# Direct taps of the pooled branches: positions (2, 5) in place of (1, 3, 5)

### Which function is being tuned?

```python
def _dyn_branch(x, w, d):
    xp = jnp.pad(x, ((0, 0), (0, 0), (d, d), (d, d)))
    out = jnp.zeros_like(x)
    k = 0
    for dy in (-d, 0, d):
        for dx in (-d, 0, d):
            patch = xp[:, :, d + dy:d + dy + H, d + dx:d + dx + W]
            out = out + patch * w[:, k:k + 1]
            k += 1
    return out
...
guidance = _conv(x, W_cat, pad=1)
outs = [x]
for i, d in enumerate((1, 6, 12, 24, 36)):
    w = jax.nn.softmax(guidance[:, 9 * i:9 * (i + 1)], axis=1)
    outs.append(_dyn_branch(x, w, d))
y = _conv(jnp.concatenate(outs, axis=1), W_scale, pad=0)
```

### What was edited?

In `branch_ops`, whole taps beside the middle one are numbered in the order of k; those whose number is in DIRECT (its first entries cut off by the count of odd taps) stay on the direct way, the others go to GpSimd. The change replaces the tuple.

```diff
 POOLED = 4
-DIRECT = (1, 3, 5)
+DIRECT = (2, 5)
```

### What does the profiler show before the change?

How to read it: one execution, slowest core, us unless ns; L and a number is a source line. 1 busy time by engine, 2 the same in 40 slices (tenths; PEclk the granted TensorE clock), 3 DMA queues, 4 the chain that set the end, 5 groups by cost and what they waited for, 6 DMA issues and landing times.

```text
span 1716.0 us, 22981 instructions
## 1 busy us (share of the span) xinstructions
PE 1324.0 (77%) x7898; PEld 914.7 (53%) x7898; DVE 1187.1 (69%) x1584; ACT 414.6 (24%) x1280; POOL 1024.7 (60%) x944
## 2 busy tenths in 40 slices
PE   4889999398899888678855686977776767766775
PEld 2455555143444344234444665966666666766665
DVE  4668678589999998998987834854455444564444
ACT  2240000314334442233431221222212212111111
POOL 4258578114334543524676877777777777777772
PEclk9889999699999999999986798999988988888887
DMA  4030000001111111133374588787877888777773
GB/s 150 25 100 1 1 0 0 26 19 53 41 44 32 56 53 28 32 107 100 92 223 141 165 276 255 210 248 231 246 228 211 252 243 244 213 237 211 210 210 116
DMA packets 104985, 228.66 MB, mean 133 GB/s; under 512 B 16740, under 2 KB 54372, under 8 KB 104620
## 3 DMA queue, kind: packets, MB, share of 16 engines
q0 software_dynamic: 59328, 191.30, 37.9%
q1 hardware_dynamic: 45548, 35.97, 6.7%
HBM read 205.15 MB, written 22.07 MB: 132 GB/s over the span
## 4 chain that ended last, share of the span: by engine, by line
POOL 26%; issue 19%; PE 17%; DVE 15%; DMA 2%; ACT 1%; DVEq 0%; POOLq 0%; ACTq 0%
POOL code_region L1781 10%; POOL early_region L1781 5%; POOL late_region L1781 5%; POOL max_region L1781 4%; PE score L1225 4%; DVE max_region L1618 4%; PE score L1204 3%; PE score L1206 3%; PE score L1205 3%; DVE x L266 2%; DVE code_region L1653 2%; PE turn_ps L1234 1%; DVE fine L1464 1%; DMA late_region<-in_codes,code 1%; DVE n_stats L151 1%
## 5 line engine op out<-in xcount | busy, mean ns | idle before, releaser
L1618 DVE SCALAR_TENSOR_TENSOR max_region<-score,nc,max_region 128x512 f32<-128x512 f32 x504 | 350.4, 738 | 30.8 <-PE score L1206 28.3
L1781 POOL DMA_INDIRECT code_region<-corners,lead_region x261 | 261.0, 1000 | 79.5 <-issue 78.6
L1653 DVE TENSOR_TENSOR code_region<-score,code_region 128x4608 f32<-128x4608 f32 x29 | 143.5, 4955 | 115.5 <-DMA code_region<-corners,lead_region 115.2
L674 POOL TENSOR_TENSOR prod_acc<-prod_acc,prod_pool 128x752 f32<-128x752 f32 (+8 forms) x112 | 149.0, 1331 | 98.1 <-DVE prod_pool L647 90.8
L1225 PE MATMUL score<-ident,code_region 128*128 128x128 f32 x1044 | 146.3, 309 | 58.5 <-DVE code_region L1653 58.5
L1225 PEld LDWEIGHTS score<-ident,code_region 128*128 128x128 f32 x1044 | 140.2, 163 | 65.5 <-DVE code_region L1653 64.0
L1398 ACT COPY code_region<-score 128x384 f32<-128x384 f32 x144 | 68.5, 478 | 378.2 <-PE score L1225 378.1
L1781 POOL DMA_INDIRECT early_region<-corners,lead_region x135 | 127.6, 945 | 40.9 <-issue 40.8
L1781 POOL DMA_INDIRECT late_region<-corners,lead_region x126 | 119.2, 946 | 43.4 <-issue 37.5
L1204 PE MATMUL score<-early_region,code_region 128*128 128x512 bf16 x320 | 122.6, 383 | 26.5 <-DVE max_region L1618 20.3
L1781 POOL DMA_INDIRECT max_region<-corners,lead_region x126 | 119.3, 947 | 38.5 <-issue 38.5
(11 more groups left out here) (200 smaller groups left out, 2649.0 us busy)
## 6 DMA issues: line engine op xcount, KB each, us to landing
corners<-lead_region SPq DMA_DIRECT2D x72, 192.0 KB, 4.4
corners<-lead_region SPq DMA_DIRECT2D x8, 576.0 KB, 6.8
code_region<-corners,lead_region POOLq DMA_INDIRECT x261, 3.7
codes_t<-in_codes_t SPq DMA_DIRECT2D x8, 512.0 KB, 3.7
codes_n<-in_codes SPq DMA_DIRECT2D x8, 512.0 KB, 3.5
x<-in_x SPq DMA_DIRECT2D x2, 1152.0 KB, 6.7
out<-x SPq DMA_DIRECT2D x4, 576.0 KB, 3.3
early_region<-corners,lead_region POOLq DMA_INDIRECT x135, 3.7
```

The costliest lines, as they stand in the source:

```text
L674: pool.tensor_tensor(to, to, v, ALU.add).then_inc(pooled, 1)
L1618: dve.scalar_tensor_tensor(r, score[SLOT[k]][:], nc2[:, m:m + 1], r, ALU.add, ALU.max).then_inc(dve_took, 1)
L1653: dve.tensor_tensor(q4, bc(wps[:, u * n:(u + 1) * n], P), q4, ALU.mult).then_inc(weighted, 1)
L1781: pool.indirect_dma_start(quads[T % SLOTS][:, k, :], None, table[j].rearrange("n s c -> n (s c)"), bass.IndirectOffsetOnAxis(index[j % B][ ...
```

### What were the times without the change?

| | before |
|---|---|
| time, median of 3 | 1720.6 us (1714.2 to 1720.62) |
| the profiled execution's own time | 1717.79 us |
| its span | 1716.0 us |
| busy TensorE / VectorE / GpSimd / ScalarE | 1324.0 / 1187.1 / 1024.7 / 414.6 us |
| mean granted TensorE clock | 0.894 |

### What happened to the run time?

The kernel now needs 0.86% more time.

| | before | after |
|---|---|---|
| time, median of 10 runs each | 1720.79 us (1714.2 to 1725.9) | 1735.81 us (1732.12 to 1739.69) |
| span of the profiled execution | 1716.0 us | 1733.0 us |
| branch stage: first product to start of the last copy of y | 220 us | 234 us |
| busy in the whole span, TensorE / VectorE / GpSimd | 1324.0 / 1187.1 / 1024.7 us | 1320.2 / 1186.0 / 1062.3 us |

The ratio is 1.0086, with a 95% interval of 1.0069 to 1.0102: slower by 15 us. The prediction had 1712 us, 1701 to 1725. From the end of the stage to the end of the kernel both take 1407 to 1408 us (308.9 to 1716.0, 325.2 to 1733.0). The stage itself is 13.7 us longer, and it begins 2.6 us later (91.3 for 88.7 us). Nothing ties the later start to the change: in the eight traces of this document, with the change and without, the stage begins between 87.1 and 91.8 us.

The account below looks back on a forecast made before the run. TensorE was taken to pace the branch stage: about 13 us of relief, less about 5 given back in the middle chunks, left 8, so 1720.6 - 8 = 1712.6. Predicted 1712 us, 1701 to 1725 for 8 times in 10.

Parts of the forecast that it names:

- That TensorE sets the pace of the whole stage: Branch stage: TensorE, busy 29.8 of each 32 us, sets the pace; its saving, about 13 us, should reach the end.
- That the middle chunks would only give back their gain: Middle chunk of each image: GpSimd needs about 35 us and paces, so about 5 us of the 13 are lost.
- That the first and last chunks would gain 8 us: Outside the middle chunks: 8 us of TensorE's 13 us gain remain, as GpSimd fills part of its waits.
- The sizes: Branch stage: TensorE loses at most 15 us, about 13 clipped; GpSimd gains about 34, from 149 to some 183 us.
- The counts of taps: Both images: 10 of 12 chunk and branch pairs lose one direct tap net; 20 fewer on TensorE, 20 additions more on GpSimd.
- The strongest way to the other side: Every chunk: GpSimd falls behind, VectorE stands at five slots; stage some 232 us, about 1732 us; slower given 0.19.
- edge waits of 49 us: Branch stage: GpSimd's waits for products, much at chunk edges; in the slower case they stay whole beside 183 us.

### Why was the prediction wrong?

The main cause of the measured 15 us: GpSimd's 20 further additions, 34 us of busy time, most of all in the middle chunk of each image, where GpSimd became the pace. With 20 additions put on GpSimd alone (24 us of busy time by the trace), TensorE untouched, the kernel took 1735.98 us (ratio 1.0080), as long as with the whole change. With one of GpSimd's additions in each of the 20 pairs of chunk and branch cut to one row, the changed kernel took 1722.85 us, the time of before within its interval. The traces of before and after put 13 us of the stage's 13.7 into the two middle chunks. Where the loss lies is shown less well than what causes it: with the old taps in the middle chunks alone the kernel took 1728.61 us, so 7 of the 15 us came back, and the rest appeared in the first and last chunks of that trace, at a granted clock of 0.92 to 0.96.

Two steps of the prediction failed. Of the 23 us between its 1712.6 us and the measured 1735.8, 8 are a gain that it booked for TensorE's relief and that did not come, and 13 are the middle chunks, for which it counted nothing; the 2 that are left are no more than traces differ by.

- **That TensorE sets the pace of the whole stage, so that its relief reaches the end: this step failed.** It was read from TensorE's 29.8 busy us of each 32. With one direct tap in each of the 20 pairs cut to a row, and nothing else changed, TensorE lost 14 us of busy time, the stage 4.7 us, and the kernel none that could be measured (ratio 1.0004, 0.9986 to 1.0021). The trace of before shows why little is to be had, in a view of nine microseconds in the middle chunk (PE, PEld, DVE, ACT, POOL):

```profile
145.00:154.00 9.00, 9.00 (x44) 5.69 (x43) 8.58 (x13) 0.00 (x0) 8.61 (x6) 1.00 0.00 0
```

  TensorE reads as 9.00 of 9, but VectorE and GpSimd were at 8.6 of 9 too. The three engines were close to a balance there, VectorE's products nearly back to back. Nine microseconds of the kernel with TensorE relieved, some 2 us earlier in the chunk:

```profile
144.00:153.00 9.00, 8.34 (x43) 5.46 (x42) 8.79 (x14) 0.00 (x0) 8.51 (x7) 1.00 0.01 2
```

  At the very place of the first view its shares are 8.05, 8.42 and 8.53: TensorE's falls and the pace hardly moves. GpSimd's rows of additions say the same. In the middle chunk before, 17 ran from 136.10 to 160.03 us with one wait of 0.28 us among them (start, length, then the work, and in brackets the wait ahead of it):

```profile
136.10 5.11 POOL L674 TENSOR_TENSOR prod_acc<-prod_acc,prod_pool 128x768 f32<-128x768 f32 x3 [1.06 <-DVE prod_pool L647]
141.49 18.54 POOL L674 TENSOR_TENSOR prod_acc<-prod_acc,prod_pool 128x672 f32<-128x672 f32 x14 [0.28 <-DVE prod_pool L647]
```

  and with TensorE relieved 19 ran without any:

```profile
132.59 27.22 POOL L682 TENSOR_TENSOR prod_acc<-prod_acc,prod_pool 128x752 f32<-128x752 f32 x19 [2.18 <-DVE prod_pool L655]
```

  So GpSimd had almost no room in these 24 us even before the change. At the end of that chunk TensorE did stand alone: from 154 to 163 us it was at 9.00 of 9, VectorE at 6.62 and GpSimd at 7.14. The relieved middle chunks are each 1.3 us shorter. In "Perfetto Trace Analysis", section "Identifying the Most-Contended Engine", the Trainium skill says that matmul busy time is no good measure of how near TensorE is to its limit, since matmuls are pipelined, and that the share of weight loads, beside the share of peak work done, is to be used instead. In the first view the two differ, 9.00 of 9 us for matmuls and 5.69 for weight loads; how far TensorE was from its limit there no run shows.

- **That the middle chunks would only give back their gain, about 5 us of 13, because GpSimd needs about 35 us there: this step failed too, and it is the larger.** GpSimd's 35 us was right (35.1 measured); what it was set against was wrong. The chunk had taken 34 us, and a chunk that GpSimd paces does not last its busy time (40.7 us for 35.1 busy). In the changed kernel GpSimd ran 20 additions without a wait:

```profile
139.97 28.91 POOL L674 TENSOR_TENSOR prod_acc<-prod_acc,prod_pool 128x768 f32<-128x768 f32 x20 [0.32 <-DVE prod_pool L647]
```

  and stood for 4 us of the chunk ahead of them and behind them, where it had no product; the gaps between additions make up the rest of the 5.6. So each middle chunk cost 6.5 us more, 13 in all, where 0 was counted.

- **That the first and last chunks would gain 8 us.** They gained nothing: 152.1 us before, 152.7 after. With the change in those chunks only, they took 157.5 us, and the kernel 1728.61 us, 0.39% slower than before.

- **The sizes.** TensorE's loss was worked out wrongly. The prediction took a full direct tap for two matmuls of 0.38 us. The row that it used has 92 records for 24 full taps, so about four to a tap, and the trace of before shows one such tap so:

```profile
148.05 1.46 PE L605 MATMUL y_ps<-prod_pe,w_scale 128*128 128x384 f32 x4
```

  The next matmul starts 1.3 us after it. All direct taps took this much in the stage before, and 81.8 us after:

```profile
L605 PE MATMUL y_ps<-prod_pe,w_scale 128*128 128x384 f32 (+9 forms) x396 | 107.9, 397 | 0.0
```

  That is 26 us less, where 13 to 15 were put. TensorE's busy time as a whole, in which matmuls that overlap count once, fell by 11 us in the changed kernel, at a lower clock, and by 16 with the thinned additions. That these lie about the forecast is luck. With nearly twice the relief that was forecast there was still no gain, which speaks the more against TensorE as the pace. GpSimd's gain was put at 34 us, to 183: measured 183.5. The counts of taps held.

- **The strongest way to the other side** came near in its numbers: GpSimd's 183 us with edge waits of 49 us, a stage of 232 us, and VectorE standing at its five slots. Measured: 183.5 us, idle 50.4 us, a stage of 233.9, and 12.2 us in which VectorE waited for a slot. Its words on where were too wide: in the trace of after only the middle chunks grew by more than about 1 us. And its idle time was no sum that "stays whole": all of GpSimd's idle in the stage was 71 us before (220.2 less 149.0) and 50 after, so 21 of the added 34 us did fit in. That 50 is close to the 49 us of waits that it was added up from is luck. The prediction had this case at 0.19.

- **The number of buffers and the clock are not the main cause.** With eight buffers in place of five the kernel took 1738.85 us, and the stage 234.6: VectorE's wait of 12.2 us for a buffer went down to 1.5, and TensorE waited 10.5 us for the accumulators instead. With matmuls that keep TensorE busy, the clock of the middle chunks rose from 0.92 to 1.00 and they still took 40.1 and 39.9 us.

In "GPSIMD Engine Reference", section "3.1 Elementwise — side-by-side cycle accounting", the Trainium skill puts a two-input addition at about twice VectorE's time. The trace has no such addition on VectorE to set beside it; the nearest agrees, 1815 ns for an addition of 128x768 on GpSimd and 950 ns for VectorE's product of that size. A full tap on the direct way spared 1.8 us of GpSimd for 1.3 to 1.5 us of TensorE.

What stays open: why the stage's gain of 4.7 us with TensorE's relief alone does not show in the kernel's median (1718.27 for 1719.08 us). In its one trace the stage began 2.6 us later than in that of before, and what follows the stage took 2.1 us longer; one first chunk took 41.8 us at a clock of 0.92 for 39.9 at 1.00. Whether that is chance was not tried. Nor is it known whether the clock below full in the first and last chunks, with the change in those chunks only, comes of the change or of chance. VectorE's own share of the pace was not tried by a kernel of its own.

### What carries over to other kernels?

Before work is moved from one engine to another, cut the stage into its repeating pieces and look for the piece where the receiver is busiest, at a scale of a few microseconds: there a sum over the stage hides that the receiver is full. A busy TensorE beside a VectorE and a GpSimd at 95% is close to a balance: here relief of TensorE alone by 14 us brought the stage 4.7 us, while 7 us more for GpSimd in a middle chunk cost 6.5 us. In the first and last chunks, where GpSimd had idle time, 20 us more of its work, with TensorE relieved, cost 0.6 us in the trace of the changed kernel. Idle time at the edges of a chunk can't be counted as room for the middle of it. And before a tap is priced from a row, its records are counted: here one tap was four records and not two.

### What did the runs show of the hardware?

In these traces TensorE's granted clock dips to half for some microseconds after TensorE has stood, and which chunk it hits differs between them. Not every such wait is followed by a dip: with the old taps in the middle chunks TensorE was busy for 1.45 us of the 3 from 169 to 172 us, and the clock stayed at 1.00. The last chunk of an image in the kernel before took 36.3 us at 0.95 in the first image and 34.9 at 1.00 in the second, the same work. The middle chunk with the thinned additions took 35.0 us at 1.00 and 37.6 at 0.91. These two pairs differ by 1.4 and 2.6 us; in a middle chunk that GpSimd paced, the clock's return to full brought 0.5 to 0.6 us. Each is from one trace a side. The half rate is 1.2 of 2.4 GHz; in "TensorE: Matmul & The Clock Gate", section "HAM oscillation — how this bites in real kernels", the Trainium skill describes such dips after waits, and the trace agrees: a stretch with 0.68 us of TensorE in 3 comes right before the one at 0.63.
